# Seams of two graph passes: lasting semaphores, later loads, rests ahead of statistics

### What does this kernel compute?

```python
def gcn_conv(h, W, b):                      # norm = dinv[src] * dinv[dst]
    m = (h @ W)[src] * norm[:, None]
    return jax.ops.segment_sum(m, dst, num_segments=n) + b
x1 = gcn_conv(layernorm(x), W1, b1)
x1 = x1 / jnp.maximum(jnp.linalg.norm(x1, axis=-1, keepdims=True), 1e-12)
x = x + gcn_conv(x1, W2, b2) + layernorm(x)
...                                         # y = layernorm(x)
fx_mid, x_mid = y @ W_fx + b_fx, y @ W_x + b_x
slice_weights = softmax((x_mid @ W_slice + b_slice) / temp)      # 8 heads of 64 slices
slice_token = einsum('bhnc,bhng->bhgc', fx_mid, slice_weights) / (slice_norm + 1e-5)
...                                         # attention among the slice tokens -> out_slice
out_x = einsum('bhgk,bhng->bhnc', out_slice, slice_weights)
return x + out_x @ W_out + b_out
```

### Which lines change?

The near passes of both convolutions take their semaphores from the context of the whole kernel, and no clearing and meeting of engines follows them. Both load one group, then wait until the seventh gather (`gathered[AHEAD]`, AHEAD is 6) has landed, and then load the others of the ring. The six loads of the mixing weights stand behind the loop of the second pass instead of ahead of it. At the second pass's start the rest of gathered tile 7 + j stands ahead of the four statistics steps of tile j instead of behind them.

```diff
+def lasting_semaphores(nc, ctx):
+
+    return lambda name: ctx.enter_context(nc.semaphore(name))
...
 def first_conv(nc, m, near):
...
-        new_semaphore = cleared_semaphores(nc, ctx)
+        new_semaphore = lasting_semaphores(nc, m.lasting) if near else cleared_semaphores(nc, ctx)
...
             for g in range(RING - 1):
+                if near and g == 1:
+                    sp.wait_ge(gathered[AHEAD], 16)
                 load_own(g, g)
                 load_x(0, g)
...
 def second_conv(nc, m, near):
...
-        new_semaphore = cleared_semaphores(nc, ctx)
+        new_semaphore = lasting_semaphores(nc, m.lasting) if near else cleared_semaphores(nc, ctx)
...
             for g in range(RING):
+                if near and g == 1:
+                    sp.wait_ge(gathered[AHEAD], 16)
                 load(g, g)
+            loop(sp, m, group)
             sp.dma_start(m.w_fx[:, :, :], m.w_fx_dram.rearrange("(k p) n -> p k n", p=P)).then_inc(m.mix_in, 16)
             sp.dma_start(m.fx_last[:, :], m.w_fx_dram[D - 1:D, :].partition_broadcast(P)).then_inc(m.mix_in, 16)
             sp.dma_start(m.w_q[:, :], m.w_q_dram).then_inc(m.mix_in, 16)
             sp.dma_start(m.w_k[:, :], m.w_k_dram).then_inc(m.mix_in, 16)
             sp.dma_start(m.w_v[:, :], m.w_v_dram).then_inc(m.mix_in, 16)
             sp.dma_start(m.w_out[:, :, :], m.w_out_dram.rearrange("(h c) n -> c h n", c=HD)).then_inc(m.mix_in, 16)
-            loop(sp, m, group)
             sp.wait_ge(m.fx_lessened, KD)
...
             for j in range(SLOTS):
+                if near:
+                    got_rest(*tile(7 + j))
                 for stage in (make_x1, make_stats, make_mean, make_var):
                     stage(0, 0, j)
-                if near:
-                    got_rest(*tile(7 + j))
...
         near = nc.values_load(m.near[0:1, 0:1], min_val=0, max_val=1)
+        m.lasting = ctx
         with nc.If(near == 1):
             first_conv(nc, m, True)
             second_conv(nc, m, True)
```

### What did one profiled run look like?

How to read it: one execution, slowest core, us unless ns; L and a number is a source line. 1 busy time by engine, 2 the same in 40 slices (tenths; PEclk the granted TensorE clock), 3 DMA queues, 4 the chain that set the end, 5 groups by cost and what they waited for, 6 DMA issues and landing times. The chain is left out here.

```text
span 3866.0 us, 101843 instructions
## 1 busy us (share of the span) xinstructions
PE 3719.7 (96%) x21746; PEld 3058.2 (79%) x21747; DVE 3285.1 (85%) x9192; ACT 2238.5 (58%) x7655; POOL 2392.8 (62%) x3170
## 2 busy tenths in 40 slices
PE   5999889999999987999999999999999989999999
PEld 4999878888888875666666666666666679999999
DVE  8999889999999977999999999999999745555555
ACT  1777656666666665666666666666666523333333
POOL 2777678888788856666666666666666423333333
PEclk8999999999999998999999999999999989999999
DMA  2888778888888874444444444444444368888886
GB/s 87 263 262 262 243 229 274 273 276 276 271 274 272 277 236 139 163 163 162 161 152 160 155 163 162 163 157 159 151 161 163 130 219 282 281 278 279 281 279 231
DMA packets 436678, 828.59 MB, mean 214 GB/s; under 512 B 32131, under 2 KB 335491, under 8 KB 411396
## 3 DMA queue, kind: packets, MB, share of 16 engines
q1 hardware_dynamic: 398852, 723.88, 55.4%
q0 software_dynamic: 37632, 102.81, 9.3%
HBM read 465.85 MB, written 360.71 MB: 214 GB/s over the span
## 5 line engine op out<-in xcount | busy, mean ns | idle before, releaser
L1680 PE MATMUL tokens_n<-weights_n,y 128*128 128x512 f32 x1564 | 735.3, 593 | 0.0
L1928 POOL TENSOR_TENSOR o_base<-o_x,b_out 128x256 f32<-128x256 f32 x392 | 276.7, 735 | 473.3 <-DVE o_out L1938 449.2
L1098 PE MATMUL agg_n<-got_n,hot_n 128*128 x2352 | 542.8, 381 | 27.1 <-DMA got_n<-messages,src_now_n 23.3
L1458 POOL TENSOR_TENSOR weights_n<-expd_n,inv_total_n 128x512 f32<-128x512 f32 x392 | 455.3, 1161 | 118.3 <-DVE inv_total_n L1553 118.1
L1919 ACT ACTIVATE o_hi<-o_turned 128x512 fp32r<-128x512 f32 x392 | 234.1, 597 | 502.2 <-PE o_turned L1907 502.2
L1098 PEld LDWEIGHTS agg_n<-got_n,hot_n 128*128 128x128 f32 x2352 | 448.3, 191 | 91.1 <-issue 30.1
L1944 DVE TENSOR_TENSOR o_lo<-o_turned,o_hi 128x512 fp32r<-128x512 f32 x392 | 271.2, 692 | 262.6 <-ACT o_hi L1919 262.6
L1644 PE MATMUL agg_n<-got_hi_n,hot_n 128*128 x1176 | 454.0, 416 | 37.3 <-DVE got_n L1535 37.3
L1419 ACT ACTIVATE expd_n<-logits_n,neg_top_n 128x64 f32<-128x64 f32 x1568 | 463.7, 307 | 0.0
L990 POOL DMA_INDIRECT got_n<-messages,src_now_n x392 | 408.6, 1042 | 85.5 <-issue 56.7
L1441 POOL DMA_INDIRECT got_n<-messages,src_now_n x392 | 399.8, 1020 | 96.0 <-issue 56.9
(11 more groups left out here) (198 smaller groups left out, 10169.7 us busy)
## 6 DMA issues: line engine op xcount, KB each, us to landing
slice_weights<-weights_n SPq DMA_DIRECT2D x98, 1024.0 KB, 4.2
o_weights<-slice_weights SPq DMA_DIRECT2D x98, 1024.0 KB, 5.9
t_rows<-in_x SPq DMA_DIRECT2D x98, 512.0 KB, 4.5
messages<-t_out SPq DMA_DIRECT2D x98, 512.0 KB, 3.2
own_n<-messages SPq DMA_DIRECT2D x98, 512.0 KB, 5.7
base_n<-in_x SPq DMA_DIRECT2D x98, 512.0 KB, 5.0
messages<-out_n SPq DMA_DIRECT2D x98, 512.0 KB, 3.4
z<-base_n SPq DMA_DIRECT2D x98, 512.0 KB, 3.5
```

The costliest lines, as they stand in the source:

```text
L1098: done = pe.matmul(agg[:, j, :], hot[:, b * SLOTS + j, n, :], got[:, bass.ds(k, 1), :].rearrange("p a d -> p (a d)"), start=n == 0, stop=n ...
L1458: pool.tensor_tensor(heads(weights[:, b, j, :]), heads(expd[:, j % 2, :]), per_head(inv_total[:, j % 2, :]), ALU.mult).then_inc(weights_ok, 1)
L1680: done = pe.matmul(tokens[c][:, :], m.y[0:rows, b % 2, j, c * P:(c + 1) * P], weights[0:rows, b, j, :], start=at == 0, stop=at == last_tile)
```

### What were the times without the change?

| what | value |
|---|---|
| time, median of 3 runs | 3871.26 us (3870.05 to 3872.11) |
| profiled execution: time, span | 3867.97 us, 3866.0 us |
| TensorE busy | 3719.7 us, 96% of the span |
| VectorE, ScalarE, GpSimd busy | 85%, 58%, 62% |
| data moved | 828.59 MB, 214 GB/s over the span |
| first instruction of `first_conv`, `second_conv`, `mix_tokens` | 474.8, 1443.8, 3099.9 us |

### What was expected?

TensorE was taken to bound both passes (96% of the span), so only the seams change: -5.6 - 6 - 2 - 3.4 + 7 = -10 us, giving 3861 us, range 3852 to 3868, with 0.68 for faster.

### Faster or slower?

The kernel needs nearly the same time, 0.19% less.

| what | before | after |
|---|---|---|
| time, median of 19 runs each | 3872.0 us (3869.76 to 3875.47) | 3865.31 us (3858.68 to 3868.06) |
| ratio after / before | | 0.9981, 95% interval 0.9974 to 0.9987 |
| profiled execution: time, span | 3867.97 us, 3866.0 us | 3865.89 us, 3864.1 us |

The change makes the kernel 6.7 us faster, 0.19%; forecast were 10 us.

A forecast was written before the change was run, and what follows sets the result against it.

The forecast's parts named there:

- Gathers ahead of the loads in the second pass: Second pass, start: with one group ahead, the seventh gather lands near 1455.6 and collection starts near 1456.6, 5.6 us won.
- Rests ahead of the statistics: Second pass, after the first collection: a tile costs VectorE about 2 us; four steps win about 6 us, TensorE still last.
- First pass: First pass, start: the seventh gather is used 3.9 us after its issue; 2 us counted as won.
- Semaphores: Seams after the first pass and from mixing to output timed with and without clearing; 1.7 us won at each of two seams.
- Late mixing weights: Second pass, end: weights issued behind the last store; pass ends near 3098 instead of the store's landing at 3091, 7 us lost.
- The strongest other way: Late weights land slower, the 9 us seam stays, gathers stay slow; only the 6 us chain won, 10 us lost, 3875 us.

### Why was the prediction near, and where its steps missed?

The main cause of the outcome is the start of the second pass: its way from the first load to the first logits (the first matmuls of the work that follows the collections) fell from 36.7 to 26.7 us. Nearly all of that came from two parts of the change: the mixing weights left that start, and the rest that VectorE makes of a gathered row went ahead of the statistics. With these two, but without the wait for the seventh gather, the way was already 27.4 to 27.6 us; with the semaphores alone changed it stayed at 37.2 us. TensorE bounds that pass, so all of it reached the pass's end (1606.4 us before against 1607.0 us after for the stretch behind it). At that end 4.7 us were given back by the late mixing weights, and about 1.6 us came from the clearing that fell away. That is 10.0 - 4.7 + 1.6 = 6.9 us, against 6.7 us measured. The forecast of 10 us had the right way, and its causes but for the wait for the seventh gather, which won nothing on balance; four of its five terms were mis-sized. That it came so near is in part luck: its gains were 17 us where 11.4 us were measured, its loss 7 us instead of 4.7 us, and the two errors offset each other in part.

- **Gathers ahead of the loads in the second pass, 5.6 us forecast.** Measured 5.57 us to the first collection (18.46 to 12.89 us). Without the wait, but with the mixing weights still late, it was 15.67 us, so the mixing weights and the ring's later groups had cost 2.8 us each. These shares are read from the profiles; no run took the mixing weights alone out of that start. The Trainium skill, page "DMA: Bandwidth & Descriptors", section "Queues, rings and completion order", states that each DMA engine takes turns among the queues that have work for it; the trace fits that, without showing the turns themselves: gathers and loads stand in two queues, and with the loads in the other queue the first collection, which needs the seventh gather, began 9.4 us after that gather's issue began, with the loads held back 3.9 us.
- **Rests ahead of the statistics, 6 us forecast.** Measured 4.4 us; with the rests put back alone the time was 3869.33 us instead of 3865.31 us. The size was not worked out closely: four steps cut from 3.9 us to the forecast's 2 us would be 7.6 us. The step that failed is that TensorE and not the gathers would be last: the loads held back for the seventh gather came down on the ninth and tenth, and the third and fourth collections waited 1.64 and 1.21 us for them. Without the wait the way from the first collection to the first logits fell by 6.3 us (18.22 to 11.88 us), the forecast size. The wait thus only moved the collision: from the first load to the first logits it is 26.7 to 27.7 us with it against 27.4 to 27.6 us without.
- **First pass, 2 us forecast.** Its first collection came 1.5 us sooner (17.64 to 16.10 us after the first load), its first product 0.2 us later (34.88 to 35.04 us). The step that failed is that what the first collection gains would be kept: here too the loads held back came down on later gathers. TensorE stood 0.96 us waiting for one in the midst of the collections, as these two rows of the timeline after show, where the kernel before ran all 48 matmuls of that stretch in one piece of 13.49 us. The four profiles without this wait took 33.4 to 34.9 us to the first product and the four with it 35.0 to 35.2 us, so it costs up to 1.8 us.

```profile
489.94 7.15 PE L1104 MATMUL agg_n<-got_n,hot_n 128*128 x18 [21.72 <-DMA got_n<-messages,src_now_n]
...
498.06 7.08 PE L1104 MATMUL agg_n<-got_n,hot_n 128*128 x30 [0.96 <-DMA got_n<-messages,src_now_n]
```

- **Semaphores, 1.7 us at each of two seams forecast.** Measured 0.8 us between the passes (6.88 to 6.09 us). At the second's end 0.7 to 1.2 us: with the semaphores alone changed the stretch to mixing fell from 13.07 to 11.87 us, with the whole change but early weights to 12.39 us. The step counted nearly everything behind a store's landing as clearing. But GpSimd's drain, the instruction with which it ends its part of a pass, and one meeting of the engines stay, and only the clearing and a second meeting fell away; in the kernel before that drain ended 0.5 us after the queue was through at the first of these seams (1442.7 and 1442.2 us) and 3.8 us after it at the second (3094.9 and 3091.1 us).
- **Late mixing weights, 7 us lost forecast.** Measured 4.7 us: with the six loads issued inside the loop the stretch from the last store to mixing took 12.39 us instead of 17.07 us, and the kernel 3860.86 us. The step that failed is the point from which the loss was counted. The forecast took the store's landing as the old end of the pass; the trace has GpSimd's drain ending 3.8 us later. The work on the weights itself ended later than forecast, 13.2 us behind the last store's issue instead of 11 us, since the last of the six landed 6.4 us behind its issue among the others.

The strongest other way, a loss of 10 us with the gathers still slow, did not come: the first seven gathers were quick once the loads were held back, and the late weights landed 5.0 to 6.4 us after their issue instead of 8.8 to 12.4 us.

What stays open: without the wait in either pass four of five runs took about 3858 us, and the changed kernel and two of its variants had single runs at 3854 to 3860 us. The traces show no difference in the passes that would give 7 us. A difference of that size is seen in mixing, 25.3 us in one profile and 29.4 to 32.6 us in seven, by TensorE's clock; but none of those quick runs was profiled.

### What carries over to other kernels?

Holding loads back until the first gathers had landed only moved the collision to the next gathers here; look at the whole start up to the steady state, not at its first instruction. Count a loss at the end of a stage from what ends that stage last, here an engine's drain and not the last store's landing. Loads that a later stage needs are better not issued behind the pass's last store: inside its loop they gave back 4.7 us at its end.

### What did the runs show of the hardware?

GpSimd's drain at the end of a pass in which it had issued gathers took 9.0 us (first pass) and 9.2 to 9.5 us (second pass), though its last gather had been issued 34 and 66 us earlier in the kernel before. Some 1.0 to 1.4 us of that was its own last operation; the drain ended some 8 us after it. At the end of three stages in which GpSimd issues no gather the drain took 0.89 us (first transform), 1.03 us (mixing) and 2.82 us (output), and ended within 0.2 us of its last operation. That the gathers are what makes the difference is not shown, since no run separates them from what else these stages differ in. TensorE's clock came to 2.4 GHz some microseconds into mixing: in one profile it stayed there over most of mixing's matmuls, in the others it did so only for a short stretch during or just behind VectorE's reciprocal of 3.35 us, and then TensorE worked on at 1.2 GHz with hardly a gap (6.00 us busy of 6.00).
